# Step 0 of each head weighed in three passes, with two homes for the spread norms and a reordered last stretch

### What is the reference?

```python
q, k, v = heads(x @ wq.T), heads(x @ wk.T), heads(x @ wv.T)      # 16, 4, 4 heads
q, k = rmsnorm(q) * q_gamma, rmsnorm(k) * k_gamma
s = 50 * tanh(q @ k.T * 128**-0.5 / 50)                          # causal mask follows
x = layernorm(x + (softmax(s) @ v) @ wo.T)
shared = mean over 2 experts of relu(x @ sw1 + sb1) @ sw2 + sb2
gates = top-6 of 32 of softmax(x @ router_w + router_b), rescaled to sum 1
routed = sum_e gates[:, e] * (relu(x @ rw1[e] + rb1[e]) @ rw2[e] + rb2[e])
x = layernorm(x + shared + routed)
```

### Which lines change?

Step 0 joins the steps that are weighed in three passes, from its column 128 on. So that the unsplit part is one tile of 128 columns, the places of its tiles in the step are exchanged, and its masks and sums with them. `prob_hi`/`prob_lo` get two buffers; `wo_hi`/`wo_lo` lose one of theirs, and wo is split at another place. The spread norms of two heads land in an idle half of `oT_lo`. VectorE adds one bank's residual ahead of the low part. In the experts' loop the weight splits go ahead of the gating; in the last steps gating goes ahead of the w2 splits, TensorE does all of `down_ahead`, then both `down_last`, then both `turn_result`, and VectorE evacuates both banks before the statistics.

```diff
 HEAD_STEPS = (
-    ((0, 0, 0, 512), (0, 3, 512, 128), (0, 1, 640, 384)),
+    ((0, 0, 512, 512), (0, 3, 0, 128), (0, 1, 128, 384)),
-STEP_MASKS = (((0, 1, 128), (512, 2, 128)), (), ...
+STEP_MASKS = (((0, 2, 128), (512, 1, 128)), (), ...
-    ((0, (0, 128), 0, "copy"), (0, (128, 512), 128, 640), (0, (384, 512), 512, None)),
+    ((0, (0, 128), 512, "copy"), (0, (128, 512), 640, 128), (0, (384, 512), 0, None)),
-PARTED = {1: 0, 3: 0, 4: 128}
+PARTED = {0: 128, 1: 0, 3: 0, 4: 128}
+OTHER_RINV = (3, 5)
-        wo_hi, wo_lo = sb("wo_hi", [P, 2, G, D], F32R), sb("wo_lo", [P, 2, G, D], F32R)
+        wo_hi, wo_lo = sb("wo_hi", [P, G, D], F32R), sb("wo_lo", [P, G, D], F32R)
-        prob_hi, prob_lo = sb("prob_hi", [P, 1024], F32R), sb("prob_lo", [P, 1024], F32R)
+        prob_hi, prob_lo = sb("prob_hi", [P, 2, 1024], F32R), sb("prob_lo", [P, 2, 1024], F32R)
+        def rinv_tile(t):
+            return f32(oT_lo[:, 1, :]) if t in OTHER_RINV else rinv_all[:]
...
             def wo_hi_part(g):
-                if g >= 2:
-                    act.wait_ge(out_projected.sem, out_projected.at(4 * G * (g - 1) - 1))
+                if g >= 1:
+                    act.wait_ge(out_projected.sem, out_projected.at(4 * G * g - 1))
...
             def prob_hi_part(n):
-                if m >= 1:
-                    user = next(u for u in range(n) if parted(u) == m - 1 and is_parted(u))
+                if m >= 2:
+                    user = next(u for u in range(n) if parted(u) == m - 2 and is_parted(u))
...
-                if g + 1 < KVH and hg == 2 and i == 3:
-                    wo_hi_part(g + 1)
+                if g >= 1 and hg == 0 and i == 4:
+                    wo_hi_part(g)
...
             # VectorE, step 0 and 1 of a head
                 if i == 0:
-                    if h == 0:
-                        norm_both(-3)
...
                         prob_lo_part(n + 1)
+                    if h == 0:
+                        norm_both(-3)
                     add(n, 2)
...
                     if n == 1:
                         wo_lo_part(0)
-                        norm_both(-2)
-                    if g + 1 < KVH and hg == 1:
+                    if g >= 1 and hg == 1:
+                        wo_lo_part(g)
+                    if g + 1 < KVH and hg == 2:
                         k_lo(g + 1, 1)
                     if h + 2 < H:
                         square_sum(nth(h + 2), 0, early_ps)
+                    if h == 0:
+                        norm_both(-2)
...
             # VectorE, step 4 of a head
                     sum_keys(h, 0)
+                    if h >= 1 and hg in (1, 2):
+                        residual(h - 1, 0, 1)
                     if h >= 1:
                         residual(h - 1, 1, 1)
                     inverse_sum(h, 0)
+                    if h >= 1 and not hg in (1, 2):
+                        residual(h - 1, 0, 1)
                     if is_parted(n + 1):
                         prob_lo_part(n + 1)
-                    if h >= 1:
-                        residual(h - 1, 0, 1)
...
-                    if g + 1 < KVH and hg == 3:
-                        wo_lo_part(g + 1)
...
             def hidden_step(g, step):
+                split_w2(g, step)
+                split_w1(g, step + 2)
                 gate_hidden(g, step)
-                if step + 2 < NSTEPS:
-                    split_w1(g, step + 2)
                 hidden_lo(g, step)
...
-            for step in range(LAST, NSTEPS - 1):
-                hidden_step(0, step)
+            gate_hidden(0, LAST)
             step, s = NSTEPS - 1, (NSTEPS - 1) % 2
             ... # gating of the last step, as before
+            split_w2(0, LAST)
+            hidden_lo(0, LAST)
             split_w2(0, step)
...
             for b in range(NB):
                 nc.vector.tensor_scalar(outT[:, 0, b * QB:(b + 1) * QB], yT[0][b], ...
+            for b in range(NB):
                 statistics(1, b)
...
-            for d in range(DC):
-                down_ahead(d, 0)
-            down_last(0)
-            for d in range(DC):
-                down_ahead(d, 1)
-            turn_result(0)
-            down_last(1)
-            turn_result(1)
+            for b in range(NB):
+                for d in range(DC):
+                    down_ahead(d, b)
+            for b in range(NB):
+                down_last(b)
+            for b in range(NB):
+                turn_result(b)
```

More of the change, by code:

```diff
@@ L41 @@
 STEP_WIDTH = (1024, 1024, 512, 1024, 1024)
-STEP_MASKS = (((0, 1, 128), (512, 2, 128)), (), ((0, 2, 256),), (), ((0, 2, 128), (512, 1, 128)))
+STEP_MASKS = (((0, 2, 128), (512, 1, 128)), (), ((0, 2, 256),), (), ((0, 2, 128), (512, 1, 128)))
 STEP_ADDS = (
-    ((0, (0, 128), 0, "copy"), (0, (128, 512), 128, 640), (0, (384, 512), 512, None)),
+    ((0, (0, 128), 512, "copy"), (0, (128, 512), 640, 128), (0, (384, 512), 0, None)),
     ((1, (0, 512), 0, 512),),
@@ L238, in layer @@
         wkv = [capped[:, n, :].rearrange("p (c k) -> p c k", c=DC) for n in range(2)]
-        wkv_hi = [w.rearrange("p (c k) -> p c k", c=DC) for w in (oT_hi[:, 0, :], prob_hi[:])]
-        wkv_lo = [w.rearrange("p (c k) -> p c k", c=DC) for w in (oT_lo[:, 0, :], prob_lo[:])]
+        wkv_hi = [w.rearrange("p (c k) -> p c k", c=DC) for w in (oT_hi[:, 0, :], prob_hi[:, 0, :])]
+        wkv_lo = [w.rearrange("p (c k) -> p c k", c=DC) for w in (oT_lo[:, 0, :], prob_lo[:, 0, :])]
         xT = prob_sum
@@ L290, in rinv_of, with rinv_before @@
                 return late_ps if b else early_ps
-            return rinv_all[:, b * QB:(b + 1) * QB]
+            return rinv_tile(t)[:, b * QB:(b + 1) * QB]
+        def rinv_tile(t):
+            return f32(oT_lo[:, 1, :]) if t in OTHER_RINV else rinv_all[:]
+        def rinv_before(t):
+            if t in OTHER_RINV:
+                return t - 2 if t - 2 in OTHER_RINV else None
+            earlier = [k for k in range(SPREAD, t) if k not in OTHER_RINV]
+            return earlier[-1] if earlier else None
         x_in = [signal(f"x_in{b}", unit=16) for b in range(NB)]
@@ L461, in _ @@
                     load_wq(1)
-                if UNITS[t] == 2:
-                    load_wo(1)
                 g, hg = divmod(UNITS[t] - 2, G)
@@ L466, in _ @@
                     load_wq(g + 2)
-                elif g >= 1 and hg == 0 and g + 1 < KVH:
+                elif g >= 0 and hg == 1 and g + 1 < KVH:
                     load_wo(g + 1)
@@ L475, in _ @@
                 sp.wait_ge(rinv_out.sem, rinv_out.at(u))
-                if u >= 1:
-                    sp.wait_ge(q_normed.sem, q_normed.at(NB * (t - 1) + 1))
-                sp.dma_start(rinv_all[:], dram["rinv"][u % 2].rearrange("b p i -> (b p i)").partition_broadcast(P)
+                if rinv_before(t) is not None:
+                    sp.wait_ge(q_normed.sem, q_normed.at(NB * rinv_before(t) + 1))
+                sp.dma_start(rinv_tile(t), dram["rinv"][u % 2].rearrange("b p i -> (b p i)").partition_broadcast(P)
                              ).then_inc(rinv_in.sem, 16)
@@ L655, in wo_hi_part @@
                 act.wait_ge(wo_in.sem, wo_in.at(g))
-                if g >= 2:
-                    act.wait_ge(out_projected.sem, out_projected.at(4 * G * (g - 1) - 1))
-                nc.scalar.activation(wo_hi[:, g % 2], wo_raw[:], ACT.Copy).then_inc(wo_hi_done.sem, 1)
+                if g >= 1:
+                    act.wait_ge(out_projected.sem, out_projected.at(4 * G * g - 1))
+                nc.scalar.activation(wo_hi[:], wo_raw[:], ACT.Copy).then_inc(wo_hi_done.sem, 1)
             def tanh(n):
@@ L695, in prob_hi_part @@
                 act.wait_ge(exp_done.sem, exp_done.at(n))
-                if m >= 1:
-                    user = next(u for u in range(n) if parted(u) == m - 1 and is_parted(u))
+                if m >= 2:
+                    user = next(u for u in range(n) if parted(u) == m - 2 and is_parted(u))
                     act.wait_ge(weighted.sem, weighted.at(user))
                 first = PARTED[n % NSTEP]
-                nc.scalar.activation(prob_hi[:, first:w], prob[:, n % 3, first:w], ACT.Copy).then_inc(prob_hi_done.sem, 1)
+                nc.scalar.activation(prob_hi[:, m % 2, first:w], prob[:, n % 3, first:w], ACT.Copy).then_inc(prob_hi_done.sem, 1)
             def o_hi(p):
@@ L972, in wo_lo_part @@
                 dve.wait_ge(wo_hi_done.sem, wo_hi_done.at(g))
-                lo(wo_lo[:, g % 2], wo_raw[:], wo_hi[:, g % 2]).then_inc(wo_split.sem, 1)
+                lo(wo_lo[:], wo_raw[:], wo_hi[:]).then_inc(wo_split.sem, 1)
             def mask(n):
@@ L986, in prob_lo_part @@
                 first = PARTED[n % NSTEP]
-                lo(prob_lo[:, first:w], prob[:, n % 3, first:w], prob_hi[:, first:w]).then_inc(prob_split.sem, 1)
+                lo(prob_lo[:, m % 2, first:w], prob[:, n % 3, first:w], prob_hi[:, m % 2, first:w]).then_inc(prob_split.sem, 1)
             def add(n, *parts):
@@ L1016, in o_lo @@
```

(15 more changed lines are left out.)

### What did one profiled run look like?

How to read it: one execution, slowest core, us unless ns; L and a number is a source line. 1 busy time by engine, 2 the same in 40 slices (tenths; PEclk the granted TensorE clock), 3 DMA queues, 4 the chain that set the end, 5 groups by cost and what they waited for, 6 DMA issues and landing times.

```text
span 656.6 us, 10137 instructions
## 1 busy us (share of the span) xinstructions
PE 638.3 (97%) x3198; PEld 525.1 (80%) x3198; DVE 498.6 (76%) x971; ACT 411.6 (63%) x511; POOL 84.8 (13%) x118
## 2 busy tenths in 40 slices
PE   8999999999999999999999999999999999999984
PEld 6887888888888888888888667888888888888863
DVE  4557889889988899888899986666666666666655
ACT  7599898779887797878867464333333333333333
POOL 1232202221122201222021310000000000000001
PEclk9999999999999999999999999999999999999999
DMA  7123121110211111110120101111111111111101
GB/s 256 10 92 94 33 65 35 33 40 25 66 33 33 33 34 33 32 29 7 33 83 1 33 8 32 49 48 48 48 48 48 48 47 46 44 48 46 46 18 64
DMA packets 25605, 30.72 MB, mean 47 GB/s; under 512 B 7392, under 2 KB 21856, under 8 KB 25568
## 3 DMA queue, kind: packets, MB, share of 16 engines
q1 hardware_dynamic: 25008, 29.86, 15.0%
q10 hardware_dynamic: 560, 0.39, 0.2%
HBM read 29.13 MB, written 1.12 MB: 46 GB/s over the span
## 4 chain that ended last, share of the span: by engine, by line
PE 85%; DVE 7%; issue 3%; ACT 2%; POOL 1%; DMA 1%; DVEq 0%; POOLq 0%; ACTq 0%; SPq 0%
PE psum_attn L1380 62%; PE psum_attn L1651 18%; PE psum_attn L1426 4%; DVE res L1043 1%; DVE prob_sum L999 1%; ACT prob_hi L700 1%; DVE key_sum L1023 1%; DVE stats L1209 1%; DVE prob_lo L913 1%; DMA rinv_all<-rinv 1%; PE psum_attn L1376 0%; POOL rstd L575 0%; ACT k_norm L801 0%; DVE prob L1243 0%; ACT qT_hi L857 0%
## 5 line engine op out<-in xcount | busy, mean ns | idle before, releaser
L848 ACT ACTIVATE capped<-psum_attn,b 128x1024 f32<-128x1024 f32 x44 | 49.1, 1117 | 148.6 <-PE psum_attn L1380 148.6
L1248 DVE TENSOR_TENSOR qT_lo<-prob,qT_hi 128x1024 fp32r<-128x1024 f32 x43 | 52.7, 1225 | 76.5 <-ACT qT_hi L857 76.5
L1380 PE MATMUL psum_attn<-x_hi,wq_hi 128*128 128x512 f32 x244 | 100.3, 411 | 1.6 <-DVE res L1043 0.7
L1380 PE MATMUL psum_attn<-x_lo,wq_hi 128*128 128x512 f32 x244 | 95.5, 391 | 0.0
L1380 PE MATMUL psum_attn<-x_hi,wq_lo 128*128 128x512 f32 x244 | 95.3, 391 | 0.0
L668 ACT ACTIVATE capped<-psum_attn 128x1024 f32<-128x1024 f32 (+1 forms) x80 | 74.7, 933 | 7.2 <-PE psum_attn L1380 7.2
L690 ACT ACTIVATE prob<-capped 128x1024 f32<-128x1024 f32 (+1 forms) x80 | 77.5, 969 | 2.2 <-DVE prob_sum L1008 2.0
L1651 PE MATMUL psum_attn<-qT_hi,wq_hi 128*128 128x512 f32 x184 | 73.2, 398 | 3.0 <-DVE qT_lo L1248 1.6
L1651 PE MATMUL psum_attn<-qT_lo,wq_hi 128*128 128x512 f32 x184 | 72.7, 395 | 0.0
L1651 PE MATMUL psum_attn<-qT_hi,wq_lo 128*128 128x512 f32 x184 | 72.5, 394 | 0.0
L1380 PE MATMUL psum_attn<-qT_hi,kT_hi 128*128 128x512 f32 (+1 forms) x192 | 68.6, 357 | 0.8 <-ACT capped L668 0.8
(11 more groups left out here) (169 smaller groups left out, 1322.5 us busy)
## 6 DMA issues: line engine op xcount, KB each, us to landing
wq_raw<-in_w SPq DMA_DIRECT2D x92, 128.0 KB, 2.0
rinv_all<-rinv SPq DMA_DIRECT2D x18, 512.0 KB, 4.0
wq_raw<-in_wq SPq DMA_DIRECT2D x4, 512.0 KB, 4.8
wo_raw<-in_wo SPq DMA_DIRECT2D x4, 512.0 KB, 4.4
prob_sum<-in_xT SPq DMA_DIRECT2D x2, 512.0 KB, 4.5
res<-in_x SPq DMA_DIRECT2D x1, 1024.0 KB, 10.1
capped<-in_wkv SPq DMA_DIRECT2D x1, 512.0 KB, 6.7
out_x<-v_all SPq DMA_DIRECT2D x1, 512.0 KB, 2.9
```

The source lines that it names most:

```text
L848: nc.scalar.activation(hidden[:, s, :], slot[s], ACT.Relu, bias=bias).then_inc(relu_done.sem, 1)
L1248: nc.vector.tensor_tensor(h_lo[:, s, :], gated[:, s, :], f32(h_hi[:, s, :]), ALU.subtract).then_inc(h_split.sem, 1)
L1380: mm = nc.tensor.matmul(out, stationary, moving, start=first and j == 0, stop=final and j == len(passes) - 1, skip_group_check=True)
```

### How fast was the old version?

| what | before |
|---|---|
| time, median of 3 (range) | 659.22 us (658.83 to 659.5) |
| the profiled execution: its time / its span | 658.4 us / 656.6 us |
| TensorE busy, weight loads | 97%, 80% |
| VectorE busy | 76% |
| ScalarE busy | 63% |
| granted TensorE clock, mean | 0.998 of full speed |
| share of the chain that ended last: PE / DVE | 85% / 7% |

### Did it help?

The kernel now needs 1.2% less time.

| what | before | after |
|---|---|---|
| time, median (range), four runs each | 659.03 us (658.43 to 659.5) | 651.2 us (650.32 to 651.51) |
| ratio, 95% interval | | 0.9877 (0.9863 to 0.989) |
| the profiled execution: its time / its span | 658.4 / 656.6 us | 651.51 / 649.7 us |

A forecast was written before the change was run, and what follows sets the result against it. TensorE was taken to bound the attention, busy 99.76 of 100 us. From 659.2 us: 4.0 less for the three passes, 1.0 more for small waits, 3.0 less at the end, giving 653.2 us, range 649.8 to 657.2 us.

The forecast's parts named there:

- three passes save 0.27 us per head: Attention, step 0: 1.45 us in three passes against 1.72 us unsplit, 4.0 us saved in 15 heads.
- VectorE at 95%: Attention: VectorE would work 19.8 of 20.8 us a head; small waits against removed ones, 1 us lost on balance.
- The gatings ahead of the w2 splits: End: TensorE's waits of 1.60 and 0.80 us for the last low parts; most of 2.4 us goes.
- The last down products ahead of the turns of the result: Very end: last bank ready sooner, first bank's statistics hide less; counted as 0.8 us more gained.
- The rival: Attention: VectorE late, TensorE waits about 0.8 us in 15 heads, 12 against 7 us gained, 664 us; chance of slower 0.09.
- the second pair of high and low parts: Attention, second prob_hi/prob_lo buffer: named among the moves that take other small waits away, within the 1 us balance.

### Why was the prediction right, and where it was off?

The forecast was 653.2 us, in a range of 649.8 to 657.2 us; measured were 651.2 us, from 659.03 us. The main cause has three parts, by runs of parts of the change. Weighing step 0 in three passes of split operands gives 2.8 us (653.95 us with that alone undone), reordering the last expert steps gives 2.8 us (656.1 us with the experts' part alone in the kernel before, beside 658.87 us without it on that chip), and the new order and buffers in the attention give the 2.2 us between those two runs. The first part exists only because of its supports: the three passes alone in the kernel before took 706.96 us.

- The forecast said that three passes save 0.27 us per head, 4.0 us in 15 heads: right per head, too high in all. Step 0 went from 1.72 to 1.45 us, and a steady head from 20.8 to 20.5 us. 2.8 us arrived in the medians, and 3.1 us between the two profiled spans (652.8 and 649.7 us): in the traces 3.5 us are gained up to the last heads and about 0.6 us comes back there, where two low parts are late. The Trainium skill ("FP8 and Floating Point Precision", "TensorE Precision Notes") says that true FP32 takes 4 passes through the array. The trace agrees: 1.72 us for 1024 unsplit columns is 0.21 us for each of four passes over 512, beside 0.23 us for a pass of 512 columns of split operands.
- VectorE at 95% was forecast to cost 1.0 us in small waits, net of the waits that the buffers and the residual's earlier place remove: this step failed, in sign. VectorE did reach 95%, yet TensorE waited for nothing between 130 and 330 us, and the order and buffers gained 2.2 us there and in the first heads. Of the small waits that were forecast, the two late low parts did come; with their 0.6 us, which the 2.8 us above already bear, the balance is still 1.6 us gained. The kernel before had lost the 2.2 us to five waits: 1.08 and 0.27 us for low parts in early heads (the second is missing in another trace of the same attention code; 0.57 us is left in the changed kernel), and 0.23 or 0.24 us three times for a residual, each of which cost a head 0.5 us (21.3 against 20.8 us). A share of busy time does not say whether work is late; the order of the program does.
- The gatings ahead of the w2 splits were to remove most of 2.4 us of TensorE's waits at the end: right. Both waits, 1.60 and 0.80 us, are gone, and with them 0.55 us for a w1 split that the forecast had not counted. The last down products ahead of the turns of the result were to bring 0.8 us more: this term failed. With the turns put back between them the kernel took 650.49 us (ratio 0.987, 0.9854 to 0.9886, against 0.9877, 0.9863 to 0.989). The end gained 2.8 us of the 3.0 us forecast, by another split.
- The rival, a late residual or low part costing 0.8 us per head and 664 us in all, did not happen but was near. With the first bank's residual put behind step 0's low part the changed kernel took 658.01 us, 6.8 us more: 0.19 us of idle time in nine heads and 0.79 us in three, each with 0.25 to 0.3 us lost beyond it. The forecast treated the second pair of high and low parts as a small help. With one pair the kernel took 683.21 us, 32 us more: ScalarE stood at the next high part until the pair was free, and TensorE then waited 20.9 us in all for ScalarE's evacuation of the projected queries. The forecast had no price for this, and that its number came out near does not bear it out.

So the forecast was 2.0 us too high: it expected 1.2 us too much of the passes and 0.2 us too much of the end, and counted the order of the attention as a loss of 1.0 us where it gained 2.2 us. These errors partly cancel; the last 0.2 us is the kernel before, at 659.22 us then and 659.03 us now.

What stays open: which of the moves in the attention (the second pair of high and low parts, the residual ahead of the other bank's in two heads of four, the other places for wo's and k's splits, the second home for norms) took away each of the five waits was not tried one by one. The 2.2 us is a difference of two medians whose intervals just touch; the same stretch of their two traces differs by 2.1 us.

### What carries over to other kernels?

Moving a step from an expensive form to a cheaper one on the engine that bounds is priced by starts in the trace, and a step that already has the new form is the best price list: 1.45 us was forecast and 1.45 us was measured. But the new work of the helpers, here VectorE and ScalarE, has to be placed before it is added: where buffers are single, an engine that runs its program in order waits for a reader and delays everything behind (32 us here), and where an operation that frees a bank stands behind new work, the bounding engine waits in every round (6.8 us here). Look at the slack of each release, not at the helper's share of busy time. In the kernel before, that residual ended at 276.10 us and the projection that needs its bank began at 276.36 us, 0.26 us later, and a low part takes 1.09 us:

```profile
275.26 0.84 DVE L1043 SCALAR_TENSOR_TENSOR res<-psum_attn,inv_sum,res 128x256 f32<-128x256 f32 x2
...
276.36 0.39 PE L1380 MATMUL psum_attn<-x_hi,wq_hi 128*128 128x512 f32 x1
```

### What did the runs show of the hardware?

- A wait costs TensorE more than its idle time shows. In the kernel before, the start behind a 0.24 us wait came 0.63 us after the one ahead and the next 0.33 us later, where undisturbed starts are 0.23 us apart: 0.50 us lost for 0.24 us shown.

```profile
254.79 0.39 PE L1380 MATMUL psum_attn<-qT_lo,kT_hi 128*128 128x512 f32 x1
255.42 0.50 PE L1380 MATMUL psum_attn<-x_hi,wq_hi 128*128 128x512 f32 x1 [0.24 <-DVE res L1043]
255.75 0.40 PE L1380 MATMUL psum_attn<-x_hi,wq_lo 128*128 128x512 f32 x1
```

  The Trainium skill ("TensorE: Matmul & The Clock Gate", "Step-by-step: what each phase is for") says that the drain of one matmul overlaps the fill of the next in a stream and only an isolated one pays for it; the trace agrees in kind, with 0.26 us paid beyond the idle time. Of these, 0.16 us is that the profile counts idle time from the end of the matmul ahead, 0.39 us behind its start, where in a stream the next one starts after 0.23 us.
- Stores that are issued close together land later: the last 256 KB landed 2.6 us after its issue when the 512 KB store was 2.5 us ahead of it (three traces), and 3.5 us after, once 4.2 us, when it was 1.0 us ahead (five traces).
